# Padding a graph kernel's edge buckets to pairs of tiles, with two matmuls on zeros ahead of each load of source block numbers

## The chip, the cores and the metric

The kernel runs on one core of a Trainium2 chip. The metric is the device time in microseconds (us) of one execution. Seven things run side by side on the core: TensorE (PE in the profile, with its weight loads shown apart as PEld), VectorE (DVE), ScalarE (ACT), GpSimd (POOL), SyncE (SP, which here only issues transfers), and the 16 DMA engines. Each engine has its own instruction stream.
## What is computed

A stack of four graph layers over 3125 nodes and 100,000 edges, with a layer norm after each: two graph convolutions, two relational convolutions over 8 edge types, two passes of a tensor product whose weights come from a small network on 48 edge attributes, and one edge-conditioned convolution. Each of these seven passes has this shape:

```
msg = f(x[src], edge data)          # gather: rows of a node table by source number
out = zeros(nodes).at[dst].add(msg) # scatter: sums by destination number
```

For the two relational layers, for instance:

```
x_src = x[src]
for r in range(8):
    msg = msg + where(edge_type == r, x_src @ W[r], 0)
agg = segment_sum(msg * norm[:, None], dst, num_segments=num_nodes)
return agg + x @ root + bias
```

## The kernel before

**Gather and scatter are matmuls.** A node number is split into a block number (`HI` = 25 blocks) and a place in the block (`P` = 125). A tile is 128 edges (`EP`). All edges of one tile have their sources in the same block and their destinations in the same window of five blocks (`WIN`). So the rows of a tile's sources come from one matmul of a 0/1 matrix (`turned`, 128 x 128 bf16) with the columns of `parts` that belong to the tile's source block, and the sums come from one matmul of another 0/1 matrix (`od`) with the messages. Values are held in three bf16 parts, so a gather in the relational and edge passes is three matmuls a tile.

**Sorting.** For this the kernel first sorts the edges on the chip. There are 125 buckets (5 destination windows x 25 source blocks). It counts them (lines 812 to 835 on PE, 1241 to 1249 on DVE), rounds each count up to whole tiles, and rounds the tiles of a destination window up to a whole group of `G` = 8 tiles (lines 1259 to 1272). The number of groups is a constant of the program that covers the worst case: `SGROUPS` = 118 groups, or `ST` = 944 tiles, where 100,000 edges fill 782. Slots that no edge fills hold padding that adds nothing. Every edge's record (64 floats) is then moved to its slot with an indirect DMA (line 515).

**Numbers in registers.** The source block of each tile and the window of each group are written to the small tile `windows`. TensorE's sequencer reads them into registers: `source_values` (line 771) loads eight block numbers for a group, one for each tile, and `run_value` (line 777) loads one window number for a group. A matmul whose operand starts at `of[j] * width` needs its address computed from a register first; that is a register instruction of its own ahead of the matmul.

**Stages**, each a loop over groups of 8 tiles, two groups (s = 0, 1) a turn: preparation (the 0/1 matrices, the small network's hidden layer and the norms, stored to HBM; lines 876 to 928 on PE), and then the passes gcn1, gcn2, rel1, rel2, ten1, ten2 and edge. The five passes other than ten1 and ten2 are called the plain ones here.

**A plain pass.** PE does `gather(n + 2)` and then `scatter(n)` (lines 1051 to 1054). `gather` (937) waits for the 0/1 matrix and for a free PSUM bank (`found_taken`), loads the eight numbers and issues 8 matmuls of 48 columns (line 959, gcn) or 24 of 128 or 144 columns (line 965, rel and edge). `scatter` (969) waits for `spread_ready`, loads the window number, and issues 8 matmuls of 240 columns (line 996, gcn and rel) or 24 of 80 (line 991, edge). DVE turns what was gathered into messages (1457) and spreads the finished pieces (1488); ACT and POOL split the messages into three bf16 pieces (698 to 709 and 550 to 562). The scatter's 0/1 matrix `od` is made by DVE in gcn (1448) and by ACT in rel and edge (`hot_rows`, lines 630 and 633), which waits until the scatter of two groups earlier is done (`added`). In ten1 and ten2 the gather uses the window number and the scatter the eight source blocks.

## Time and profile before

| | us |
|---|---|
| median of 3 runs | 7317.0 (7310.99 to 7318.03) |
| the profiled execution | 7315.66 |
| its span, first to last instruction | 7312.8 |
| sorting and all before it | 1235 |
| preparation | 713 |
| gcn1, gcn2 | 507, 497 |
| rel1, rel2 | 755, 757 |
| ten1, ten2 | 875, 982 |
| edge | 797 |

The stages' ends were read from the matmuls on zeros that open and close the sums (lines 764 and 768); some 180 us lie in the short stretches between the passes. TensorE's matmuls are busy for 70% of the span, VectorE for 70%, ScalarE for 45% and GpSimd for 35%. No engine is busy throughout, so each stage has to be read by itself. An idle engine costs something only where the next work of the whole loop waits for it. The mean granted clock of TensorE is 0.667 of its full 2.4 GHz; the hardware grants either 1.0 (2.4 GHz) or 0.5 (1.2 GHz), and a mean between them is a mixture in time.

### The profile page before, as it was taken

Reading aid. Unit: us, or ns where it says so; the run is one execution under the profiler, and the core shown is the slowest. Engines: PE = TensorE matmul, PEld = TensorE weight load, DVE = VectorE, ACT = ScalarE, POOL = GpSimd, SP = SyncE. Lnnn points to the kernel's source line nnn. Section 1 sums busy time; section 2 is a strip of 40 time slices with the busy share of each in tenths; the row PEclk is TensorE's granted clock in tenths of the full one; section 3 lists DMA queues with packets and bytes.
Section 4 is the critical chain, followed back from the end, with each engine's and each line's share of the span. In section 5 each row is a group of like instructions: output and inputs, shape, how many; then the busy total and the mean of one; then the engine's idle time right before and its main releaser. Section 6 shows DMA issues by size and latency. Waiting matters only on the chain. (4 is left out here: it accounts for less than half of the span.)

```text
span 7312.8 us, 162460 instructions
## 1 busy us (share of the span) xinstructions
PE 5140.2 (70%) x43132; PEld 3425.8 (47%) x43133; DVE 5083.4 (70%) x8798; ACT 3276.3 (45%) x8343; POOL 2591.9 (35%) x3632
## 2 busy tenths in 40 slices
PE   4444445777666666677767777788878888867676
PEld 1222222444344444455545555555546666645555
DVE  8666665444688777555555555999989999965555
ACT  0433333333211111366656666555555555546665
POOL 1777776000133333111111111555544444411111
PEclk9667666888655555555555555777778888866666
DMA  4111112666544222111111111222211121112221
GB/s 186 49 47 48 49 48 69 207 208 207 157 123 123 79 62 63 36 42 40 41 32 42 40 41 40 60 63 63 63 53 55 55 56 57 55 30 44 45 44 38
DMA packets 482760, 522.83 MB, mean 71 GB/s; under 512 B 173289, under 2 KB 264551, under 8 KB 482728
## 3 DMA queue, kind: packets, MB, share of 16 engines
q1 hardware_dynamic: 425512, 418.85, 20.7%
q10 hardware_dynamic: 32128, 77.83, 3.1%
q0 software_dynamic: 25088, 25.74, 1.1%
q8 instruction: 18, 0.29, 0.0%
q14 instruction: 14, 0.11, 0.0%
HBM read 356.65 MB, written 165.58 MB: 71 GB/s over the span
## 5 line engine op out<-in xcount | busy, mean ns | idle before, releaser
L965 PE MATMUL ps<-parts,turned 128*128 x16992 | 1630.1, 258 | 382.0 <-issue 369.4
L630 ACT ACTIVATE od<-iota,lo_ring 128x128 bf16<-128x128 f32 x4720 | 1443.4, 388 | 885.1 <-PE ps L996 390.0
L965 PEld LDWEIGHTS ps<-parts,turned 128*128 128x128 bf16 x16992 | 1320.5, 112 | 870.3 <-issue 660.4
L552 POOL TENSOR_TENSOR rest<-message,pieces 128x128 f32<-128x128 f32 (+1 forms) x826 | 517.0, 626 | 2587.8 <-ACT pieces L705 2587.8
L996 PE MATMUL ps<-spr,od 128*128 128x240 bf16 x3776 | 818.1, 396 | 249.2 <-issue 183.5
L547 POOL TENSOR_TENSOR prod<-prod 128x640 f32<-128x640 f32 x472 | 690.0, 1462 | 853.6 <-DVE prod L1539 853.6
L515 POOL DMA_INDIRECT sorted_cells<-cell,row_at x784 | 823.5, 1050 | 398.4 <-issue 247.0
L1007 PE MATMUL ps<-wfc,hidden 49*128 49x320 f32 x3776 | 838.2, 568 | 79.8 <-DVE prod L1539 68.0
L1539 DVE TENSOR_TENSOR prod<-ps,chosen 128x640 f32<-128x640 f32 x944 | 733.6, 813 | 54.4 <-DVE tsum L1553 23.5
L1482 DVE TENSOR_TENSOR prod<-ps,region 128x1024 f32<-128x1024 f32 x236 | 288.9, 1224 | 663.2 <-PE ps L965 663.2
L705 ACT CAST pieces<-message 128x128 bf16<-128x128 f32 (+1 forms) x826 | 249.6, 302 | 1079.3 <-DVE message L1465 608.9
L996 PEld LDWEIGHTS ps<-spr,od 128*128 128x128 bf16 x3776 | 479.8, 138 | 453.1 <-issue 321.2
L1492 DVE TENSOR_TENSOR spr<-pieces,region 128x1920 bf16<-128x1920 bf16 x590 | 679.8, 1152 | 12.5 <-POOL pieces L557 11.1
L633 ACT ACTIVATE od<-od,ones 128x1024 bf16<-128x1024 bf16 x590 | 677.3, 1148 | 19.1
L847 PE MATMUL ps<-spr,turned 128*128 128x512 bf16 x588 | 287.1, 626 | 543.8 <-DVE od L1182 543.8
L709 ACT CAST pieces<-rest 128x128 bf16<-128x128 f32 (+1 forms) x826 | 255.4, 309 | 643.4 <-POOL rest L552 643.4
L630 ACT ACTIVATE meta<-iota,cell 128x128 bf16<-128x128 f32 x784 | 239.6, 388 | 653.3 <-DVE cell L1350 653.3
L1007 PEld LDWEIGHTS ps<-wfc,hidden 49*128 49x128 f32 x3776 | 396.2, 231 | 264.2 <-DVE prod L1539 155.6
L557 POOL TENSOR_TENSOR pieces<-rest,pieces 128x128 bf16<-128x128 f32 (+1 forms) x826 | 428.4, 519 | 241.5 <-ACT pieces L709 241.5
L1486 DVE TENSOR_REDUCE message<-prod 128x128 f32<-128x1024 f32 (+1 forms) x354 | 447.5, 1264 | 12.2
L959 PE MATMUL ps<-parts,turned 128*128 x1888 | 261.4, 219 | 204.6 <-issue 204.6
L1474 DVE TENSOR_TENSOR prod<-ps,ring_ea 128x432 f32<-128x432 f32 x354 | 175.4, 551 | 326.4 <-PE ps L965 326.4
(242 smaller groups left out, 6586.4 us busy)
## 6 DMA issues: line engine op xcount, KB each, us to landing
turned<-turned_src SPq DMA_DIRECT2D x472, 256.0 KB, 2.7
lo_wide<-lo_rows SPq DMA_DIRECT2D x236, 256.0 KB, 4.0
turned<-turned_dst SPq DMA_DIRECT2D x236, 256.0 KB, 2.7
hidden_all<-prod ACTq DMA_DIRECT2D x118, 384.0 KB, 3.6
hidden<-hidden_all SPq DMA_DIRECT2D x472, 96.0 KB, 2.3
sorted_cells<-blank ACTq DMA_DIRECT2D x2, 15104.0 KB, 70.4
cell<-sorted_cells SPq DMA_DIRECT2D x118, 256.0 KB, 4.3
turned_dst<-turned SPq DMA_DIRECT2D x118, 256.0 KB, 4.4
```

The costliest lines, as they stand in the source:

```text
L515: pool.indirect_dma_start(sorted_cells, bass.IndirectOffsetOnAxis(ap=row_at[:, s, j:j + 1], axis=0), cell[:, s, j, :], None).then_inc(move ...
L547: T.tensor_tensor(of[:, :, :, 0:ni // 2], of[:, :, :, 0:ni // 2], of[:, :, :, ni // 2:ni], ALU.add).then_inc(q.halved, 1)
L552: T.tensor_tensor(rest[:, s, :, 0:width], message[:, s, :, 0:width], pieces[:, s, :, 0:width], ALU.subtract).then_inc(q.rest_ready, 1)
L557: T.tensor_tensor(pieces[:, s, :, 2 * width:3 * width], rest[:, s, :, 0:width], pieces[:, s, :, width:2 * width], ALU.subtract).then_inc(q ...
L630: last = A.activation(to[:, j, :], iota[:, 0:EP], ACT.Abs, bias=lo(j), scale=-1.0)
L633: return A.activation(to, to, ACT.Relu, bias=ones[:, 0:1], scale=-1.0).then_inc(done, 1)
L965: last = M.matmul(o, lhs, view[:, part, bass.ds(of[j] * width, width)], start=part == 0, stop=part == PARTS - 1)
L996: last = M.matmul(banks(4, 7)[:, bass.ds(of[j] * WSTRIDE, WIN * WIDE)], lhs, spr[:, s, j, :], start=False, stop=False, skip_group_check=True)
L1007: last = M.matmul(bank(2 + 2 * (u % 2) + v)[:, 0:W2], hidden[rows, s, u * EP:(u + 1) * EP], wfc2[n][rows, :], start=True, stop=True)
L1486: V.tensor_reduce(to, wide, X, ALU.add).then_inc(q.message_ready, 1)
L1492: V.tensor_tensor(spr[:, s, :, :].rearrange("p g (h n two) -> p g h n two", h=WIN, two=2), bc(pieces[:, s, :, 0:WIDE].rearrange("p g (n tw ...
L1539: V.tensor_tensor(prod[:, 2 * u:2 * u + 2, :].rearrange("p g (j i) -> p g j i", i=ni), ps[:, b:b + 2, 0:W2].rearrange("p g (j i) -> p g j ...
```

## The change

Buckets are rounded up to pairs of tiles (`PAIR` = 256 edges) in place of single tiles, and a destination window to whole groups of four pairs (`GP` = 4). Two neighbouring tiles 2k and 2k + 1 of a group then always share their source block, so `source_values` loads four numbers for eight tiles, in the plain passes' gathers and in the scatters of ten1 and ten2. Since a bucket now wastes up to 255 slots, the constants grow: (100000 + 125 x 255) // 256 + 5 x 3 = 530 pairs, `SGROUPS` = 132 (from 118) and `ST` = 1056 (from 944). Every loop over sorted groups runs 132 times.

In the gathers of the five plain passes, two matmuls of 128 x 512 on zeros (`FILL` = 2) are issued into PSUM bank 7 after the two waits and ahead of the load of the numbers. No sum uses bank 7 in these passes.

To make room in SBUF, `cell` and `blank` now share the memory of `mixed`, and `hidden` is half as large. Loop order is the same.

```diff
-SGROUPS = 2 * -(-((EDGES + BUCKETS * (EP - 1)) // EP + WIN * (G - 1)) // (2 * G))
+PAIR = 2 * EP
+GP = G // 2
+SPAIRS = (EDGES + BUCKETS * (PAIR - 1)) // PAIR + WIN * (GP - 1)
+SGROUPS = 2 * -(-(SPAIRS // GP) // 2)
+FILL = 2
...
-        cell = sb("cell", [EP, 2, G, CELL])
-        mixed = sb("mixed", [P, HI, EDGE_COLS])
+        mixed_flat = sb("mixed", [EP, HI * EDGE_COLS])
+        mixed = mixed_flat[0:P, :].rearrange("p (h c) -> p h c", h=HI)
+        cell = mixed_flat[:, 0:2 * G * CELL].rearrange("p (s g c) -> p s g c", s=2, g=G)
-        hidden = sb("hidden", [EP, 2, G * EP])
+        hidden = sb("hidden", [EP, 2, G // 2 * EP])
...
             def source_values(i, s):
                 _, values = nc.values_load_multi_w_load_instructions(
-                    windows[0:1, 0, group_of(2 * i + s)], engines=[mybir.EngineType.PE], min_val=0, max_val=HI - 1,
+                    windows[0:1, 0, bass.ds((2 * i + s) * GP, GP)], engines=[mybir.EngineType.PE], min_val=0, max_val=HI - 1,
-                return values
+                return [values[j // 2] for j in range(G)]
...
                     pe.wait_ge(q.found_taken, earlier[name] + 2 * i + s + 1)
+                    if not tensor:
+                        for _ in range(FILL):
+                            M.matmul(bank(7), zb[:, 0:EP], zb, start=True, stop=True)
                     of = [run_value(i, s)] * G if tensor else source_values(i, s)
...
-            ts(x_t, bank(2)[:, 0:EP], float(EP - 1), 1.0 / EP, ALU.add, ALU.mult)
+            ts(x_t, bank(2)[:, 0:EP], float(PAIR - 1), 1.0 / PAIR, ALU.add, ALU.mult)
...
-            ts(run_pad, run, float(G - 1), 1.0 / G, ALU.add, ALU.mult)
+            ts(run_pad, run, float(GP - 1), 1.0 / GP, ALU.add, ALU.mult)
-            stt(run, run_over, float(G), run, ALU.mult, ALU.subtract)
+            stt(run, run_over, float(GP), run, ALU.mult, ALU.subtract)
-            ts(first, first, float(EP), None, ALU.mult)
+            ts(first, first, float(PAIR), None, ALU.mult)
```

How PE's instructions stand is read from the two programs. An `ISA` row is a register instruction of the sequencer, mostly an address for the matmul behind it. First the gather of rel1, for the first two tiles of a group, before:

```order
420 L772 TENSOR_LOAD windows [waits typed_found_taken,typed_turned_in0]
421 L965 ISA
422 L965 MATMUL ps<-parts,turned 128x128
423 L965 ISA
424 L965 MATMUL ps<-parts,turned 128x128
425 L965 ISA
426 L965 MATMUL ps<-parts,turned 128x128
427 L965 ISA
428 L965 MATMUL ps<-parts,turned 128x128
429 L965 ISA
430 L965 MATMUL ps<-parts,turned 128x128
431 L965 ISA
```

and the same place in the changed kernel, where lines 950, 777 and 973 are the matmuls on zeros, the load and the gather's matmuls:

```order
372 L950 MATMUL ps<-zeros 128x512 [waits typed_found_taken,typed_turned_in0]
373 L950 MATMUL ps<-zeros 128x512
374 L777 TENSOR_LOAD windows
375 L973 ISA
376 L973 MATMUL ps<-parts,turned 128x128
377 L973 ISA
378 L973 MATMUL ps<-parts,turned 128x128
379 L973 ISA
380 L973 MATMUL ps<-parts,turned 128x128 x4
381 L973 ISA
```

Each of the three address computations (one a bf16 part) now serves two tiles, so the second tile's three matmuls follow with nothing between them: 12 register instructions for 24 matmuls, where there were 24. The waits moved from the load to the first matmul on zeros.

The second place is the turn from a scatter to the next gather inside the loop of rel1, before:

```order
572 L975 REGISTER_ALU [waits typed_spread_ready]
573 L778 ISA [waits typed_onehot_ready]
574 L778 TENSOR_LOAD windows
575 L996 ISA
576 L996 MATMUL ps<-spr,od 128x240 x8
577 L942 REGISTER_ALU [waits typed_turned_in1]
578 L772 ISA [waits typed_found_taken]
579 L772 TENSOR_LOAD windows
580 L965 ISA
581 L965 MATMUL ps<-parts,turned 128x128
```

and in the changed kernel:

```order
458 L983 REGISTER_ALU [waits typed_spread_ready]
459 L783 ISA [waits typed_onehot_ready]
460 L783 TENSOR_LOAD windows
461 L1004 ISA
462 L1004 MATMUL ps<-spr,od 128x240 x8
463 L947 REGISTER_ALU [waits typed_turned_in1]
464 L950 MATMUL ps<-zeros 128x512 [waits typed_found_taken]
465 L950 MATMUL ps<-zeros 128x512
466 L777 ISA
467 L777 TENSOR_LOAD windows
468 L973 ISA
```

The scatter and its load of one number stand as they were; the matmuls on zeros stand between the scatter's eight matmuls and the load.

## Rows read from the trace of the kernel before

**Rows 1.** The page: TensorE's granted clock in 40 slices, tenths of full speed.

```profile
PEclk9667666888655555555555555777778888866666
```

**Rows 2.** Table by stage: stretch, us, busy us (x count) by engine, clock, DMA.

```profile
core 0: us, PE busy (x) PEld busy (x) DVE busy (x) ACT busy (x) POOL busy (x), PEclk, DMA share, GB/s
...
1235.00:1948.00 713.00, 510.93 (x5433) 323.34 (x5432) 307.47 (x976) 238.38 (x356) 59.78 (x126) 0.82 0.64 197
1948.00:2455.00 507.00, 340.42 (x1892) 220.33 (x1891) 416.30 (x708) 70.27 (x236) 190.36 (x236) 0.50 0.41 122
...
2472.00:2969.00 497.00, 342.70 (x1893) 221.05 (x1894) 351.63 (x591) 70.26 (x236) 195.41 (x238) 0.50 0.22 62
...
3013.00:3768.00 755.00, 583.52 (x3782) 412.39 (x3779) 414.17 (x354) 477.87 (x1289) 119.59 (x354) 0.53 0.15 41
...
4578.00:5453.00 875.00, 725.00 (x7556) 483.95 (x7556) 814.79 (x1418) 509.88 (x1290) 517.34 (x590) 0.78 0.22 62
...
5472.00:6454.00 982.00, 837.02 (x10384) 599.78 (x10385) 944.00 (x1418) 490.81 (x1289) 442.36 (x590) 0.81 0.20 55
...
6506.00:7303.00 797.00, 560.91 (x5666) 449.93 (x5666) 460.85 (x591) 477.86 (x1289) 118.32 (x352) 0.66 0.22 43
```

**Rows 3.** PE in order of time, rel1: start, us, what, count, idle before.

```profile
3304.24 3.27 PE L965 MATMUL ps<-parts,turned 128*128 x24 [1.03 <-issue]
3308.06 1.78 PE L996 MATMUL ps<-spr,od 128*128 128x240 bf16 x8 [0.55 <-issue]
3310.38 3.21 PE L965 MATMUL ps<-parts,turned 128*128 x24 [0.54 <-issue]
3314.10 1.78 PE L996 MATMUL ps<-spr,od 128*128 128x240 bf16 x8 [0.51 <-ACT od L633]
3316.95 3.25 PE L965 MATMUL ps<-parts,turned 128*128 x24 [1.07 <-issue]
```

**Rows 4.** Line 772, loads of eight numbers: count, ns min/median/max.

```profile
L772 PEldq TENSOR_LOAD <-windows x826: 1917/1928/2328, 1948.5 to 7286.6; - x166
```

**Rows 5.** Line 778, loads of one number, likewise.

```profile
L778 PEldq TENSOR_LOAD <-windows x944: 283/293/772, 1258.1 to 7300.3; - x189
```

**Rows 6.** Line 965, its matmuls and register instructions, likewise.

```profile
L965 PE MATMUL ps<-parts,turned x16992: 188/268/300, 3014.8 to 7291.6; 128*128 x200
L965 PEldq FUSED_REGOPS  x9558: 46/46/60, 3014.7 to 7291.5; - x200
```

**Rows 7.** PE early on, at clock 1.0: two on zeros, eight of 128 columns.

```profile
141.41 0.59 PE L768 MATMUL ps<-zeros 128*128 128x512 bf16 x2
...
145.40 0.61 PE L833 MATMUL ps<-turned,ones_b 128*128 128x128 bf16 x8
```

**Rows 8.** Line 768, matmuls on zeros, ns min/median/max.

```profile
L768 PE MATMUL ps<-zeros x20: 379/632/634, 141.4 to 7302.3; 128*128 128x512 bf16 x20
```

**Rows 9.** PE in order of time, two on zeros at clock 0.5.

```profile
1235.10 1.05 PE L768 MATMUL ps<-zeros 128*128 128x512 bf16 x2
```

**Rows 10.** ACT in order of time, the same stretch of rel1.

```profile
3309.94 2.45 ACT L630 ACTIVATE od<-iota,lo_ring 128x128 bf16<-128x128 f32 x8 [1.97 <-PE ps L996]
...
3314.30 0.30 ACT L709 CAST pieces<-rest 128x128 bf16<-128x128 f32 x1 [0.54 <-POOL rest L552]
```

**Rows 11.** Waits in rel1: who for whom, us in total, times, longest.

```profile
ACT od L630 <- PE ps L996: 195.5, 116, 3.7
```

**Rows 12.** Waits in gcn1.

```profile
DVE chosen L1462 <- PE ps L959: 62.9, 117, 2.4
```

**Rows 13.** Waits in gcn2.

```profile
DVE chosen L1462 <- PE ps L959: 115.4, 118, 2.5
```

**Rows 14.** Waits in edge.

```profile
ACT od L630 <- PE ps L991: 236.9, 116, 3.3
```

**Rows 15.** PE in order of time, edge.

```profile
6806.59 3.22 PE L965 MATMUL ps<-parts,turned 128*128 x24 [1.20 <-issue]
6810.35 1.70 PE L991 MATMUL ps<-spr,od 128*128 128x80 bf16 x24 [0.54 <-issue]
```

More of the change, by code:

```diff
@@ L141, in gnn_kernel @@
         iota_b = sb("iota_b", [EP, 256], bf16)
-        windows = sb("windows", [1, 2, EP * G], u16)
+        windows = sb("windows", [1, 2, SGROUPS * GP], u16)
         window_of = sb("window_of", [EP, 2, G], u16)
@@ L162, in gnn_kernel @@
         tau_i = lo_wide[:, :, :].rearrange("p s c -> p (s c)").bitcast(i32)[:, 512:512 + G]
-        blank = sb("blank", [EP, 8, CELL])
+        blank = mixed_flat[:, 2 * G * CELL:2 * G * CELL + 8 * CELL].rearrange("p (q c) -> p q c", q=8)
         counted = scratch.bitcast(bf16)[:, 0:2 * G * C_ALL].rearrange("p (s g c) -> p s g c", s=2, g=G)
@@ L354, in _ @@
             sp.wait_ge(windows_out, 16)
-            sp.dma_start(windows[:, :, :], windows_of.unsqueeze(0)).then_inc(windows_in, 16)
+            sp.dma_start(windows[:, :, :], windows_of[:, 0:SGROUPS * GP].unsqueeze(0)).then_inc(windows_in, 16)
             for s in range(2):
@@ L772, in source_values @@
                 _, values = nc.values_load_multi_w_load_instructions(
-                    windows[0:1, 0, group_of(2 * i + s)], engines=[mybir.EngineType.PE], min_val=0, max_val=HI - 1,
+                    windows[0:1, 0, bass.ds((2 * i + s) * GP, GP)], engines=[mybir.EngineType.PE], min_val=0, max_val=HI - 1,
                     skip_runtime_bounds_check_because="the window numbers are made on the chip and clamped there")
-                return values
+                return [values[j // 2] for j in range(G)]
             def run_value(i, s):
                 _, values = nc.values_load_multi_w_load_instructions(
-                    windows[0:1, 1, bass.ds((2 * i + s) * G, 1)], engines=[mybir.EngineType.PE], min_val=0,
+                    windows[0:1, 1, bass.ds((2 * i + s) * GP, 1)], engines=[mybir.EngineType.PE], min_val=0,
                     max_val=WIN - 1,
```

## The prediction

> **What bounds the kernel now.** I read the granted clock of the page first, then the table by stage, then the waits of each stage, and last PE, ACT and the register loads in order of time. The question for each stage is what one group of 8 tiles costs and who sets that, because the change adds 14 groups to 118 everywhere and takes work from PE's sequencer in some places only.
>
> Divided by 118 groups, the stages cost [rows 2]: preparation 6.0 us, gcn1 4.30, gcn2 4.21, rel1 and rel2 6.40, ten1 7.4, ten2 8.3, edge 6.75.
>
> In rel1 PE sets the pace, though its array is not full. Gathers start 6.14 and 6.57 us apart [rows 3]; ACT waits for PE's scatter for 195.5 us in all [rows 11]. In each group PE has two gaps that nothing but its own issue explains, 0.5 to 1.1 us each [rows 3]. They are the sequencer's: a load of eight numbers takes 1.928 us [rows 4], a load of one 0.293 [rows 5]. The spread of the eight-number load is small (1.917 to 1.928, min to median), whatever the array is doing, and it starts while the scatter's matmuls are still running: 1.93 us end just ahead of the gather at 3310.38, so the load began at about 3308.3, inside the scatter of 3308.06 to 3309.84 [rows 3, 4]. The load overlaps with queued matmuls and does not wait for them. Inside the gather the 24 matmuls are (3.21 - 0.29) / 23 = 0.127 us apart, a register instruction ahead of each [rows 3, 6]. Edge looks the same, with ACT waiting 236.9 us [rows 14, 15]. In gcn1 and gcn2 it is DVE that waits for the gather, 62.9 and 115.4 us [rows 12, 13]. ten1 and ten2 are DVE's: busy 815 of 875 and 944 of 982 us [rows 2]. Preparation moves 197 GB/s with the DMA engines at 0.64, the highest of any stage [rows 2].
>
> **What the padding costs.** Fourteen more groups at today's price, in the stages where PE's sequencer is not the limit: preparation at most 14 x 6.04 = 85, and 80 since its loop is a little shorter than the stage; ten1 14 x 7.3 = +102; ten2 14 x 8.3 = +116. The scatters of ten1 and ten2 also load four numbers in place of eight, but DVE is busy 93 and 96% there, so I take nothing for that (at most its idle 60 and 38 us, of which most is the start and end of the stage). The longer blank fill at the start ends well before the first record is moved, and a few arrays of 1056 columns in place of 944 add 3. Together +301.
>
> **What the plain passes save.** From one number to eight a load grows by (1.928 - 0.293) / 7 = 0.234 us a number [rows 4, 5], so four take 0.293 + 3 x 0.234 = 0.99 us: 0.93 less. In rel and edge 12 of 24 address steps go. Matmuls of 128 columns with none between were 0.056 us apart ((0.61 - 0.22) / 7, with 0.22 as one matmul's own length) [rows 7], so each step gone frees at least 0.127 - 0.056 = 0.07, together 0.85 and up to 1.2 if the sequencer is faster still. I take 0.9. In gcn 4 of 8 go, 0.3.
>
> PE's sequencer would then need 6.40 - 0.93 - 0.90 = 4.57 us a group in rel, 6.75 - 1.83 = 4.92 in edge, and 4.21 - 1.23 = 2.98 in gcn2, if the matmuls on zeros cost it nothing.
>
> **What is late next.** Three others come into question.
> ACT: in rel its chain from the start of the 0/1 matrix to the end of the last cast is 3309.94 to 3314.60, 4.66 us [rows 10]; the stage without ACT's wait gives (755 - 195.5) / 118 = 4.74 [rows 2, 11], and edge (797 - 236.9) / 118 = 4.75 [rows 2, 14].
> DVE: gcn1 (507 - 62.9) / 118 = 3.76, gcn2 (497 - 115.4) / 118 = 3.23 [rows 2, 12, 13].
> The array: two matmuls on zeros take 1.05 us at clock 0.5, of which 0.63 is the second one's own length, so they are 0.42 apart and the pair occupies the array for 0.85 us; at 1.0 it is 0.59 - 0.38 = 0.21, or 0.43 the pair [rows 7 to 9]. That is 0.82 and 0.41 ns a column. Then at 0.5 a group of rel needs 8 x 240 columns 1.57, zeros 0.85, 24 x 128 columns 2.53: 4.95 us; at 1.0 it needs 0.80 + 0.43 + 1.34 = 2.6. Edge: 24 x 80 columns 1.58, zeros 0.85, 24 x 144 columns 2.85: 5.3; at 1.0 2.7. gcn: 1.57 + 0.85 + 8 x 48 columns 0.32 = 2.7; at 1.0 1.4.
>
> **The matmuls on zeros.** They stand behind the scatter's matmuls and run while the load of 0.99 us runs. At 0.5 the scatter began 0.25 us before the load, so 1.57 + 0.85 - 0.25 - 0.99 = 1.2 us of array time is still ahead of the gather when its numbers are there. The array becomes the limit at 0.5 and none at 1.0. Their cover is the load and ACT's 4.7 us; if that cover is gone they cost up to 0.85 a group. Today the clock is 0.53 in rel, 0.50 in gcn and 0.66 in edge, while preparation, ten1 and ten2 had 0.82, 0.78 and 0.81 [rows 1, 2]; with the zeros the array of rel would be busy without a break at 0.5, so I expect a mixture there. Between 4.7 (ACT) and 5.0 to 5.1 (array at 0.5, with a little friction) I take 4.9 for rel; for edge, between 4.75 and 5.4, 5.0; for gcn2, DVE's 3.23 plus small gaps, 3.4; for gcn1 3.85.
>
> The Trainium skill ("TensorE: Matmul & The Clock Gate", on what is actually happening) says that the halved clock is the default and that sustained activity of the array releases it. The rows agree that there are two levels and that denser stages have the higher; by that rule alone the zeros would hold the full clock in all five passes, and the sum would be that of the second case below.
>
> **The sum**, in us of the span, new groups x 132 less the stage now: rel1 and rel2 4.9 x 132 = 647, -108 and -110; edge 660, -137; gcn2 449, -48; gcn1 508, +1. With +301 that is -101. The profiled execution had a span of 7312.8 and a time of 7315.7, 1.3 below the median of 7317.0, so the median goes to about **7216**.
>
> **The rivals.**
> *Full clock everywhere.* ACT and DVE set all five passes: rel 4.7 (620), edge 4.75 (627), gcn2 3.25 (429), gcn1 3.76 (496). Sum -135 - 137 - 170 - 68 - 11 + 301 = -220: **7097**. For it: preparation ran at 0.82 with PE busy 72% [rows 2]. Against: rel is at 0.53 with PE busy 77%, by the same count.
> *Half clock stays.* The array at 0.5 sets rel at 5.1 (673) and edge at 5.4 (713), gcn as forecast: -82 - 84 - 84 - 48 + 1 + 301 = +4, **7321**. For it: rel's clock of 0.53 and gcn's of 0.50 now.
> *The zeros land on PE's chain* (slower). If the array's backlog of 0.85 us a group delays the gather's first matmul and nothing behind makes it good, because the scatter and DVE's next step hang on that gather, rel costs 4.57 + 0.85 = 5.42 (715), edge 5.77 (762), gcn2 3.83 (506), gcn1, by 4.30 - 1.23 + 0.85, 3.92 (517): -40 - 42 - 35 + 9 + 10 + 301 = +203, **7520**. For it: gather and scatter alternate strictly on PE. Against: the load ran beside the scatter's matmuls [rows 3, 4]. The forecast's gain of 101 is spread over 660 gathers, so it decides at 0.15 us: if each pair of zeros costs the loop that much more than I allow, nothing is won.
> *The load does not get shorter* with four numbers, being two fixed prices: PE's sequencer keeps the 0.93 us and sets rel at 5.50 (726), edge at 5.85 (772), gcn2 at 3.91 (516) and gcn1 at 4.0 (528): -29 - 31 - 25 + 19 + 21 + 301 = +256, **7573**. Two lengths of load are all that the trace has, so it can't be ruled out; the padding would be bare cost.
>
> **How the numbers follow.** Forecast 48 in 100; full clock 17; half clock stays 16; zeros on the chain 12; load not shorter 3; anything else 4, most of it above. The forecast's own range, 0.1 us a group either way in rel and edge and 0.15 in gcn, with 30 for the stages that only grow, is 7130 to 7300. For 8 in 10 the range has to take in full clock and half clock and part of the way to the chain case: 7070 to 7390. A measurement of this kernel can tell about 0.2% (15 us) from no change. Faster by more than that: the forecast, full clock, and a third of half clock, 0.70. Within it: most of the rest of half clock, 0.08. Slower: 0.22.
>
> **What would show it.** Loads of four numbers of 0.99 us, and loads of one as before. Pairs of tiles in the gather: three matmuls about 0.125 apart and three at 0.107 or less. Stages of about 793 (preparation), 508, 449, 647, 647, 977, 1098 and 660 us. In rel and edge the wait of ACT for the scatter down from 1.7 and 2.0 us a group to a few tenths; a clock clearly above 0.53 in rel. DVE's wait for the gather in gcn2 nearly gone. If the clock in rel stays near 0.5 and gathers come every 5.0 us or more, it is the third case or the fourth; if the array idles after the zeros and yet the period is above 5, the fourth. I would be wrong altogether if ten1, ten2 or preparation grew by more than 12%, which the changed pitch of the rows in HBM could do to the transfers; the trace of before has only the one pitch.

## The result, and the profile after

The changed kernel takes 7062.0 us (median of 4 runs, 7057.12 to 7065.8) beside 7317.5 for the kernel before (7310.99 to 7324.41): a ratio of 0.965, 95% interval 0.9634 to 0.9667. That is 154 us less than the 7216 forecast and 8 us below the low end of the range. The profiled execution took 7059.06 us.

The page of the kernel after, its first line and the granted clock in 40 slices, as in [rows 1]:

```profile
span 7057.2 us, 175667 instructions
PEclk9677676888878889899989997777778888887999
```

The table by stage of the kernel after, in the order preparation, gcn1, gcn2, rel1, rel2, ten1, ten2, edge, as in [rows 2]:

```profile
core 0: us, PE busy (x) PEld busy (x) DVE busy (x) ACT busy (x) POOL busy (x), PEclk, DMA share, GB/s
1234.80:2025.00 790.20, 564.89 (x6074) 360.70 (x6074) 343.10 (x1087) 268.76 (x398) 63.72 (x140) 0.84 0.66 199
2025.00:2514.50 489.50, 330.09 (x2380) 189.35 (x2382) 454.08 (x792) 78.59 (x264) 213.12 (x264) 0.84 0.49 141
2532.00:2949.50 417.50, 271.45 (x2380) 179.96 (x2380) 381.51 (x659) 78.59 (x264) 218.07 (x266) 0.98 0.29 83
2992.00:3614.00 622.00, 428.95 (x4427) 317.60 (x4494) 464.36 (x397) 528.73 (x1443) 133.16 (x396) 0.99 0.20 56
3652.00:4273.50 621.50, 428.16 (x4427) 315.88 (x4494) 464.04 (x397) 530.00 (x1444) 133.21 (x396) 0.99 0.20 56
4288.50:5258.50 970.00, 804.48 (x8451) 501.76 (x8452) 906.82 (x1584) 565.13 (x1443) 578.39 (x660) 0.76 0.22 63
5277.50:6373.00 1095.50, 904.31 (x11617) 623.06 (x11618) 1056.17 (x1586) 549.39 (x1443) 494.90 (x660) 0.80 0.19 55
6424.00:7047.00 623.00, 443.05 (x6535) 343.24 (x6602) 520.29 (x660) 528.84 (x1443) 131.97 (x394) 0.97 0.31 62
```

Beside the stages of before and the forecast:

| stage, us | before | forecast | after | after less forecast |
|---|---|---|---|---|
| preparation | 713 | 793 | 790 | -3 |
| gcn1 | 507 | 508 | 489.5 | -18.5 |
| gcn2 | 497 | 449 | 417.5 | -31.5 |
| rel1, rel2 | 755, 757 | 647 each | 622, 621.5 | -50.5 |
| ten1 | 875 | 977 | 970 | -7 |
| ten2 | 982 | 1098 | 1095.5 | -2.5 |
| edge | 797 | 660 | 623 | -37 |
| the rest of the span | | +3 | -2 | -5 |

The three stages that only grow came out within 1%. Most of the miss lies in the five plain passes: 137.5 of the 155 us by which the span is shorter than forecast.

The register loads of the kernel after (count, ns min/median/max), of four numbers and of one, and the matmuls on zeros:

```profile
L777 PEldq TENSOR_LOAD <-windows x924: 983/994/1398, 2025.8 to 7032.1; - x185
L783 PEldq TENSOR_LOAD <-windows x1056: 282/292/1735, 1256.7 to 7044.7; - x176
L950 PE MATMUL ps<-zeros x1121: 378/379/635, 2026.2 to 7032.7; 128*128 128x512 bf16 x187
```

Four numbers take 0.994 us where 0.99 was forecast from the lengths for one and eight [rows 4, 5]. Of the matmuls on zeros most ran in 0.378 us, their length at full clock [rows 8].

Waits in rel1 of the kernel after (who for whom, us in total, times, longest), which answer to [rows 11]; in rows of waits, `PE ps L1004 <- DVE spr L1500` says that TensorE's matmuls of line 1004 waited for DVE to write `spr` in line 1500:

```profile
PE ps L1004 <- DVE spr L1500: 154.6, 130, 3.4
DVE spr L1500 <- POOL pieces L562: 143.5, 129, 3.4
ACT pieces L714 <- POOL rest L557: 71.9, 132, 0.5
DVE prod L1490 <- PE ps L973: 6.3, 4, 4.9
```

ACT waited 195.5 us for PE's scatter before; no such wait is left. PE now waits 1.2 us a group for DVE's spread, which waits for GpSimd, which waits for ACT's second cast. ACT itself has one short wait in a group, for GpSimd's remainder, 71.9 / 132 = 0.54 us. Its busy time and that wait make (528.7 + 71.9) / 132 = 4.55 of the 4.71 us a group.

PE in order of time in rel1 of the kernel after (start, us, what, count, idle before), which answers to [rows 3]:

```profile
3305.22 0.99 PE L1004 MATMUL ps<-spr,od 128*128 128x240 bf16 x8 [1.28 <-DVE spr L1500]
3306.05 0.59 PE L950 MATMUL ps<-zeros 128*128 128x512 bf16 x2
3307.13 1.80 PE L973 MATMUL ps<-parts,turned 128*128 x24 [0.49 <-issue]
3310.01 0.99 PE L1004 MATMUL ps<-spr,od 128*128 128x240 bf16 x8 [1.08 <-DVE spr L1500]
```

ACT in the same stretch, which answers to [rows 10]:

```profile
3302.39 0.30 ACT L714 CAST pieces<-rest 128x128 bf16<-128x128 f32 x1 [0.55 <-POOL rest L557]
3302.75 2.45 ACT L635 ACTIVATE od<-iota,lo_ring 128x128 bf16<-128x128 f32 x8
3305.23 1.15 ACT L638 ACTIVATE od<-od,ones 128x1024 bf16<-128x1024 bf16 x1
3306.29 0.28 ACT L710 CAST pieces<-message 128x128 bf16<-128x128 f32 x1
3307.12 0.30 ACT L714 CAST pieces<-rest 128x128 bf16<-128x128 f32 x1 [0.55 <-POOL rest L557]
```

The gather fell from 3.21 us [rows 3] to 1.80, and from one second cast to the next ACT takes 4.73 us with a single gap of 0.55. The pace has gone from PE's sequencer to ACT. That is the picture that the forecast had at its floor of 4.7 us, without the share of half clock that it put on top.

### The profile page after: what moved, and what is told of

It is laid out like the page before. It is cut to its first block and busy times, and to the rows that moved or that the text cites. A ratio compares the mean times of both kernels' runs of the same rounds, so it can differ in the third digit from the quotient of the medians.

```text
span 7057.2 us, 175667 instructions
## 1 busy us (share of the span) xinstructions
PE 4829.9 (68%) x49031; PEld 3133.1 (44%) x49241; DVE 5551.5 (79%) x9554; ACT 3590.1 (51%) x9211; POOL 2796.3 (40%) x3968
## 5 line engine op out<-in xcount | busy, mean ns | idle before, releaser
L635 ACT ACTIVATE od<-iota,lo_ring 128x128 bf16<-128x128 f32 x5280 | 1613.7, 388 | 78.2 <-PE ps L994 59.7
L973 PE MATMUL ps<-parts,turned 128*128 x19008 | 1298.6, 230 | 120.7 <-issue 118.4
L973 PEld LDWEIGHTS ps<-parts,turned 128*128 128x128 bf16 x19008 | 1118.3, 111 | 569.4 <-issue 495.1
L1015 PE MATMUL ps<-wfc,hidden 49*128 49x320 f32 x4224 | 970.4, 579 | 278.7 <-DVE prod L1547 275.1
L1500 DVE TENSOR_TENSOR spr<-pieces,region 128x1920 bf16<-128x1920 bf16 x660 | 764.2, 1158 | 358.4 <-POOL pieces L562 356.1
L520 POOL DMA_INDIRECT sorted_cells<-mixed,row_at x784 | 823.7, 1051 | 397.7 <-issue 246.9
L1004 PE MATMUL ps<-spr,od 128*128 128x240 bf16 x4224 | 557.0, 278 | 489.0 <-DVE spr L1500 425.1
L1015 PEld LDWEIGHTS ps<-wfc,hidden 49*128 49x128 f32 x4224 | 432.6, 233 | 528.7 <-DVE prod L1547 436.5
L1004 PEld LDWEIGHTS ps<-spr,od 128*128 128x128 bf16 x4224 | 384.3, 101 | 590.5 <-issue 563.9
L635 ACT ACTIVATE meta<-iota,mixed 128x128 bf16<-128x128 f32 x784 | 239.6, 388 | 653.0 <-DVE mixed L1358 653.0
L1559 DVE TENSOR_REDUCE message<-prod 128x64 f32<-128x512 f32 (+1 forms) x528 | 389.7, 738 | 1.6 <-POOL prod L552 1.6
L950 PE MATMUL ps<-zeros 128*128 128x512 bf16 x1121 | 372.3, 401 | 20.0 <-DMA turned<-turned_src 6.7
```

What stands on the lines that cost most here:

```text
L520: pool.indirect_dma_start(sorted_cells, bass.IndirectOffsetOnAxis(ap=row_at[:, s, j:j + 1], axis=0), cell[:, s, j, :], None).then_inc(move ...
L635: last = A.activation(to[:, j, :], iota[:, 0:EP], ACT.Abs, bias=lo(j), scale=-1.0)
L973: last = M.matmul(o, lhs, view[:, part, bass.ds(of[j] * width, width)], start=part == 0, stop=part == PARTS - 1)
L1004: last = M.matmul(banks(4, 7)[:, bass.ds(of[j] * WSTRIDE, WIN * WIDE)], lhs, spr[:, s, j, :], start=False, stop=False, skip_group_check=True)
L1015: last = M.matmul(bank(2 + 2 * (u % 2) + v)[:, 0:W2], hidden[rows, s, u * EP:(u + 1) * EP], wfc2[n][rows, :], start=True, stop=True)
L1500: V.tensor_tensor(spr[:, s, :, :].rearrange("p g (h n two) -> p g h n two", h=WIN, two=2), bc(pieces[:, s, :, 0:WIDE].rearrange("p g (n tw ...
```

## The experiments

Four questions: what the parts of the change are worth; whether the clock carries any of it; what the matmuls on zeros cost; and whether ACT really sets the pace now. Times are medians; each ratio is to the kernel before on the same chip. The stretches of the tables were cut by hand and miss up to 4 us of some stages.

**Without the matmuls on zeros.** The changed kernel with

```diff
-FILL = 2
+FILL = 0
```

> The changed kernel without the two matmuls on zeros; all else as changed. Theory (cover): after the change ACT (4.7 us a group in rel and edge) and DVE (3.2 and 3.7 in gcn2 and gcn1) set the plain passes, and the array has room even at half clock: rel 1.57 + 2.53 = 4.1 us a group. The clock of the plain passes falls back to 0.5 to 0.7 and the time hardly moves: 7040 to 7100 us. Rival (the clock carries the gain): at half clock a scatter is 0.8 and a gather 1.2 us longer on the way from one group's sums to the next one's, rel and edge go back to about 5.0 us a group and gcn grows by 0.2: 7062 + 3 x 132 x 0.3 + 2 x 132 x 0.2 = 7230 us or more.

Measured: 7082.1 us, 0.9685 (0.9669 to 0.9702). The clock of gcn is back at half; that of rel and edge is not, against the expectation. Table by stage of this kernel: gcn1, gcn2, rel1, edge:

```profile
2029.00:2515.00 486.00, 318.15 (x2106) 202.53 (x2104) 453.50 (x791) 78.59 (x264) 213.39 (x264) 0.50 0.49 143
2536.00:2950.00 414.00, 297.76 (x2107) 203.91 (x2105) 381.60 (x659) 78.58 (x264) 218.74 (x266) 0.50 0.29 84
2996.00:3614.00 618.00, 400.35 (x4221) 314.73 (x4220) 466.23 (x396) 528.70 (x1443) 133.62 (x396) 0.93 0.20 56
6426.00:7063.00 637.00, 437.93 (x6313) 385.51 (x6312) 514.09 (x660) 529.66 (x1443) 132.47 (x394) 0.89 0.31 60
```

Measured from the matmuls on zeros that open a stage to those that close it, gcn2 takes 417.5 us at clock 0.50 here and 418.3 at 0.98 in the kernel after: the array's clock is worth nothing there. rel reaches 0.93 with no zeros at all and has the same length, 621.1 for 621.9 us; the padding alone, below, with the same matmuls in 857 us, has 0.53. Only edge is longer, 639.5 for 623.3 us. So the zeros are worth 20 of the 256 us. No run has rel at half clock with the rest of the change, so what the clock would be worth there is not shown.

**The matmuls on zeros alone.** The kernel before with

```diff
+FILL = 2
...
                     pe.wait_ge(q.found_taken, earlier[name] + 2 * i + s + 1)
+                    if not tensor:
+                        for _ in range(FILL):
+                            M.matmul(bank(7), zb[:, 0:EP], zb, start=True, stop=True)
```

> The kernel before with the two matmuls on zeros ahead of each load of eight numbers in the plain passes; 118 groups, 24 address steps a gather. Theory (cover): PE's sequencer still sets these passes (load 1.93 us, steps 0.127 us apart), so a full clock buys little: clock of the plain passes 0.9 or more, time 7250 to 7330 us. Rival (the clock carries the gain): rel falls from 6.4 us a group by the 0.8 us that the scatter gets shorter, edge likewise, gcn by 0.5: 7317 - 118 x (3 x 0.8 + 2 x 0.5) = 6920 us.

Measured: 7319.3 us (10 runs), 1.0006 (0.9997 to 1.0016). Table by stage of this kernel, rel1 and edge:

```profile
3017.00:3770.00 753.00, 588.87 (x3947) 409.01 (x4004) 414.25 (x354) 477.89 (x1289) 119.58 (x354) 0.80 0.14 41
6513.00:7303.00 790.00, 583.34 (x5818) 420.39 (x5877) 461.01 (x591) 477.91 (x1289) 118.35 (x352) 0.86 0.22 43
```

The clock rose from 0.53 to 0.80 in rel1 and from 0.66 to 0.86 in edge [rows 2], short of the 0.9 expected, and the stages took 753 for 755 and 790 for 797 us. Two gathers of its rel1 in order of time:

```profile
3308.64 3.17 PE L969 MATMUL ps<-parts,turned 128*128 x24 [0.32 <-issue]
...
3314.72 3.17 PE L969 MATMUL ps<-parts,turned 128*128 x24 [0.91 <-issue]
```

Behind the zeros the array still stands idle for its sequencer, 0.32 and 0.91 us, and the gathers start 6.08 us apart (6.14 and 6.57 in the kernel before [rows 3]). So the zeros don't eat up what the faster scatter frees: a faster array gave nothing while the sequencer set the pace.

**The padding alone.** The changed kernel without zeros, in which each tile again has a number of its own: the four numbers are loaded twice, and odd tiles take theirs from the second load, so that eight numbers are loaded and all 24 address steps stand.

```diff
-FILL = 2
+FILL = 0
...
+                twice = [nc.values_load_multi_w_load_instructions(
...
+                    for _ in range(2)]
-                return [values[j // 2] for j in range(G)]
+                return [twice[j % 2][j // 2] for j in range(G)]
```

> Pairs and 132 groups, but no zeros, and the four numbers are loaded twice into registers of their own, the second set used for odd tiles: eight numbers and one address step for each matmul, as before. The bare price of the padding. Theory: every stage from preparation on costs what it did a group: 5887 us in 118 groups become 6585, so 7317 + 698 - 10 = about 8005 us (two loads of four have a start of 0.06 us more each), within 7960 to 8080. Rival (padding tiles are cheaper, or transfers suffer from the new row pitch): below 7900, or above 8100.

Measured: 8080.1 us, 1.1053 (1.1034 to 1.1071), at the upper end of what was expected. Table by stage of this kernel, rel1:

```profile
3233.00:4090.00 857.00, 650.85 (x4219) 460.36 (x4217) 463.41 (x396) 534.95 (x1443) 133.61 (x396) 0.53 0.14 40
```

That is 6.49 us for each of 132 groups, where before had 6.40 for each of 118; a second load of four is a little dearer than four more numbers in one. This kernel costs 763 us more than the one before. An estimate of the padding's own part is 14 of 118 groups in all the stages of [rows 2], 5883 x 14 / 118 = 698 us; the rest I put down to the second load, which was not measured apart. The short load with the shared addresses then gives 998 back (8080 to 7082).

**Eight numbers loaded, four used.** The changed kernel, its `windows` longer by four numbers, with

```diff
-                    windows[0:1, 0, bass.ds((2 * i + s) * GP, GP)], engines=[mybir.EngineType.PE], min_val=0, max_val=HI - 1,
+                    windows[0:1, 0, bass.ds((2 * i + s) * GP, 2 * GP)], engines=[mybir.EngineType.PE], min_val=0, max_val=HI - 1,
```

> The changed kernel with zeros and shared addresses, but each load of source blocks brings eight numbers, of which four are used: 1.93 us in place of 0.99. Theory (the sequencer's time is what was saved, half of it by the load): PE's sequencer sets the plain passes again, rel at 5.2 to 5.5 us a group, edge 5.4 to 5.8, gcn2 3.9, gcn1 4.0: 7400 to 7520 us. Rival (the load hides behind the scatter, and only the address steps counted): 7062 to 7150 us.

Measured: 7298.2 us (10 runs), 0.9979 (0.9969 to 0.9988). This lies between the two expectations: the load counts, but for less than I gave it. Table by stage of this kernel, rel1, edge:

```profile
3113.00:3757.00 644.00, 427.56 (x4419) 316.08 (x4484) 463.50 (x396) 530.06 (x1443) 133.69 (x396) 0.99 0.19 54
6600.00:7282.00 682.00, 445.42 (x6511) 343.90 (x6577) 515.61 (x660) 534.92 (x1443) 132.51 (x394) 0.97 0.28 56
```

Waits in its rel1:

```profile
DVE prod L1490 <- PE ps L973: 172.0, 131, 5.3
```

DVE waits for the gather in all but one group, so PE sets the pace, at 644 / 132 = 4.88 us a group. Take the longer load off (0.93) and PE would need about 3.95 in rel with the change in full, an estimate, since no run shows PE at its own pace there; the forecast had 4.57.

**The 24 address steps back, the load still short.** The changed kernel, with the address of each odd tile computed by another formula, so that it isn't shared:

```diff
+                    def column(j, width):
+                        if tensor or j % 2 == 0:
+                            return of[j] * width
+                        return (of[j] + of[j]) * (width // 2)
...
-                                 last = M.matmul(o, lhs, view[:, part, bass.ds(of[j] * width, width)],
+                                 last = M.matmul(o, lhs, view[:, part, bass.ds(column(j, width), width)],
```

> The changed kernel with four numbers a load and zeros, but the address of every odd tile is computed anew from the same register by another formula: 24 address steps for 24 matmuls (8 for 8 in gcn), as before. Together with the run that loads eight numbers this splits the gain. Theory (a step gone frees its whole 0.127 us, because a matmul without one costs the sequencer nothing): rel 4.87 - 0.93 + 12 x 0.127 = 5.46 us a group, edge 5.75, gcn2 3.3, gcn1 3.75; 7062 + 132 x (0.77 + 0.77 + 1.05 + 0.15 + 0.07) = 7430 us. Rival (my forecast's price, 0.07 us a step): rel 4.8, edge 5.1, gcn as it is: 7062 + 132 x 0.6 = 7140 us.

Measured: 7446.5 us, 1.0181 (1.0165 to 1.0197). Table by stage of this kernel, rel1:

```profile
3020.00:3747.00 727.00, 620.69 (x4486) 432.02 (x4487) 463.55 (x396) 532.74 (x1443) 133.38 (x396) 0.90 0.17 48
```

and one of its gathers, at full clock:

```profile
3303.54 3.22 PE L979 MATMUL ps<-parts,turned 128*128 x24 [0.46 <-issue]
```

This is close to the theory's 7430. At a clock of 0.90 rel1 still takes 727 / 132 = 5.51 us a group, and the gather 3.22 us, where it took 3.21 at 0.53 [rows 3] and takes 1.80 with shared addresses. Against PE's 3.95 the 12 steps cost (5.51 - 3.95) / 12 = 0.13 us each. Against the padding alone, whose load is 0.93 us or more longer, rel1 is 6.49 - 5.51 = 0.98 shorter, as the loads say. Undone singly, the load costs 236 us and the address steps 385; together they are worth 998 (in kernels without zeros). The two don't add up to that, because with both in, ACT sets the pace in rel and edge and DVE in gcn, and the first part of each undoing is hidden behind them: in rel 4.71 - 3.95 = 0.76 us a group.

**Eight matmuls on zeros.** The changed kernel with

```diff
-FILL = 2
+FILL = 8
```

> The changed kernel with eight matmuls on zeros ahead of each load in place of two: at full clock 8 x 0.216 = 1.73 us of array time a gather. Where do they stop being free? Theory (cover: ACT's 4.7 and DVE's 3.1 to 3.7 us): the array needs 0.82 + 1.73 + 1.34 = 3.9 us in rel, 4.1 in edge, 2.8 in gcn, all below the stage's pace, so 7062 to 7110 us. Rival (the zeros land on PE's chain, scatter to next gather): six more cost 1.3 us a group less the load's 0.99 that they run beside, so 0.5 or more in five passes: 7062 + 660 x 0.5 = 7390 us.

Measured: 7066.4 us, 0.9663 (0.9648 to 0.9677). Table by stage of this kernel, rel1:

```profile
2998.00:3618.00 620.00, 538.38 (x5275) 384.12 (x5273) 475.19 (x396) 528.72 (x1443) 133.30 (x396) 0.99 0.20 56
```

Eight in place of two cost 4 us in all, less than the spread of either kernel's runs (8.7 and 7.2 us). At full clock and behind ACT's pace the array takes up this work almost for nothing. That is the opposite of the rival in which the backlog lands on PE's chain.

**Zeros in edge alone.** Since only edge seemed to gain by them:

```diff
-                    if not tensor:
+                    if name == "edge":
```

> The changed kernel with the matmuls on zeros in the edge pass alone. Without any of them the edge pass was 16 us longer, rel and gcn no longer by over 1 us, though gcn fell to clock 0.50. Theory (only edge needs them, since its array at half clock is the fullest, 4.4 us of 4.7): 7060 to 7070 us, clock of gcn 0.50 and of rel 0.93. Rival (they act through the clock that the next stage inherits): 7075 us or more.

Measured: 7108.4 us, 0.972 (0.9707 to 0.9733), well above what the theory gave and above the 7082 with no zeros anywhere. The rival's number (7075 or more) fits; its reason, a clock that the next stage inherits, is not tested by this run. The six executions fall in two: the profiled one took 7059.15, the other five 7101.87 to 7119.93. To see a long one the same kernel was profiled once more:

> The kernel with zeros in the edge pass alone once more, for the profile. Its profiled execution took 7059 us, its five timed ones 7102 to 7120, so some stage has a longer form that the first profile did not catch. Theory (rel, at clock 0.93 without zeros, sometimes stays at half clock, where PE's chain is longer than ACT's 4.7 us): 7100 to 7120 us here, with rel1 or rel2 at over 4.75 us a group and a clock under 0.9. Rival (gcn, at 0.50, is what varies): rel at 4.68, gcn1 or gcn2 longer by some 50 us in all.

Measured: 7104.7 us, a long one. Both expectations failed: rel and gcn are as in the short one, and the edge pass itself differs. rel1 has a clock of 0.93 and gcn2 one of 0.50 in both. Table of stretches of the long execution: the whole edge pass, an early stretch of it, and a later one:

```profile
6426.00:7091.00 665.00, 497.48 (x6581) 399.40 (x6582) 512.71 (x661) 533.31 (x1443) 132.05 (x394) 0.87 0.29 58
6500.00:6580.00 80.00, 57.21 (x865) 43.39 (x862) 68.35 (x87) 69.53 (x191) 17.04 (x51) 1.00 0.32 63
6600.00:6900.00 300.00, 229.06 (x2926) 186.53 (x2926) 226.47 (x295) 238.53 (x643) 59.15 (x177) 0.84 0.29 58
```

and the later stretch of the short one:

```profile
6600.00:6900.00 300.00, 213.90 (x3232) 162.21 (x3229) 254.80 (x323) 260.18 (x711) 65.13 (x195) 1.00 0.32 64
```

In one and the same execution edge runs at first at full clock and 4.6 us a group (5 operations of DVE a group: 87 / 5 groups in 80 us), and then at 0.84 and 5.1 us a group (295 / 5 groups in 300 us). The short one keeps to 4.6 and clock 1.00 from 6500 us on.

What the lower clock does there stands in the long execution's rows in order of time, from the later stretch:

```profile
6706.01 3.07 PE L973 MATMUL ps<-parts,turned 128*128 x24 [0.74 <-issue]
...
6709.22 1.49 DVE L1482 TENSOR_TENSOR prod<-ps,ring_ea 128x432 f32<-128x432 f32 x3 [2.47 <-PE ps L973]
...
6710.61 1.82 PE L973 MATMUL ps<-parts,turned 128*128 x24 [0.20 <-issue]
...
6716.29 3.07 PE L973 MATMUL ps<-parts,turned 128*128 x24 [0.73 <-issue]
```

Every second gather takes 3.07 us in place of 1.82, DVE waits 2.47 us for it, and two groups take 10.28 us, 5.14 each. From 6600 to 6900 us DVE waits 71.5 us for gathers in the long execution and 5.0 in the short one. So a half clock does cost time in edge, about 0.5 us a group, and by these waits it does so through the chain from the gather to DVE, while the array itself is not full.

**Zeros in edge and one other kind of pass.**

```diff
-                    if not tensor:
+                    if name in ("rel1", "rel2", "edge"):
```

> The changed kernel with zeros in rel1, rel2 and edge, none in gcn1 and gcn2. Theory (rel varies without zeros; gcn is DVE's and does not care for the clock): 7055 to 7070 us in every execution, gcn at clock 0.50 and 3.14 and 3.68 us a group. Rival (gcn varies without zeros): 7100 us or more in most executions.

Measured: 7060.8 us (7059.34 to 7066.69), 0.9652 (0.9635 to 0.9668). And with `("gcn1", "gcn2", "edge")` in that place:

> The changed kernel with zeros in gcn1, gcn2 and edge, none in rel1 and rel2. Theory (rel varies without zeros): 7090 to 7120 us in most executions, rel at clock 0.93 or less. Rival (gcn varies without zeros): 7055 to 7070 us in every execution.

Measured: 7064.2 us (7059.86 to 7065.89), 0.9653 (0.9637 to 0.9669). Either is enough for the short form of edge in four runs of four, so zeros are not needed in any one pass ahead of it. I had expected the gcn kernel to be long at times, by a theory that rel has to run at full clock ahead of edge; its rel has 0.92, as the long one's has 0.93, so that theory is gone. gcn2 takes 414 us in both kernels, at clock 0.50 in the first and 0.98 in the second.

**ACT's order.** If ACT sets the pace in rel and edge, then filling its wait for GpSimd between the two casts must shorten them. Two of the eight steps that build the next group's 0/1 matrix go in between:

```diff
+                EARLY = 2
...
-                with act.Fori(0, SSTEPS) as i:
-                    for s in range(2):
-                        if own:
-                            onehots(i, s)
-                        first(i, s)
-                        second(i, s)
+                def one(i, s, following):
+                    first(i, s)
+                    if following:
+                        hot_start(*following)
+                    second(i, s)
+                    if following:
+                        hot_finish(*following)
```

`hot_start` makes the first `EARLY` steps of the next group's matrix, after the wait for the scatter that last read that buffer, and `hot_finish` the others.

> The changed kernel with another order on ACT in rel1, rel2 and edge: the first two of the eight steps that make the next group's 0/1 matrix stand between the two casts, where ACT waits 0.55 us a group for GpSimd. Theory (ACT's chain of 4.7 us now sets these passes): 4.25 to 4.45 us a group there, 7062 - 3 x 132 x 0.35 = 6925 us, within 6890 to 6990. Rival (the chain gather, message, pieces, spread, scatter over two groups sets them as much as ACT does): no gain, 7040 to 7080 us.

Measured: 7031.6 us, 0.9612 (0.9598 to 0.9627): a gain of 30 us on the change, well under what the theory gave and over what the rival did. From the opening to the closing matmuls on zeros, rel1 fell from 4.71 to 4.59 us a group and edge from 4.72 to 4.70. In order of time, rel1 of this kernel:

```profile
3302.58 0.99 PE L1036 MATMUL ps<-spr,od 128*128 128x240 bf16 x8 [0.80 <-DVE spr L1532]
...
3303.67 0.69 ACT L709 ACTIVATE od<-iota,lo_ring 128x128 bf16<-128x128 f32 x2 [0.51 <-PE ps L1036]
...
3304.27 0.28 ACT L730 CAST pieces<-rest 128x128 bf16<-128x128 f32 x1
...
3304.63 0.43 POOL L562 TENSOR_TENSOR pieces<-rest,pieces 128x128 bf16<-128x128 f32 x1 [0.95 <-ACT pieces L730]
...
3305.21 1.16 DVE L1532 TENSOR_TENSOR spr<-pieces,region 128x1920 bf16<-128x1920 bf16 x1 [0.78 <-POOL pieces L562]
...
3307.09 0.99 PE L1036 MATMUL ps<-spr,od 128*128 128x240 bf16 x8 [1.25 <-DVE spr L1532]
```

A ring: the scatter ends, the two early steps may begin, the second cast stands behind them, then GpSimd, DVE's spread and the next scatter, 4.51 us from one scatter to the next. Each early step on it costs 0.3 us or more. So the last kernel has one:

```diff
-                EARLY = 2
+                EARLY = 1
```

> The other order on ACT with one early step in place of two (rel1, rel2, edge). With two early steps rel took 4.56 us a group and a ring showed: end of a scatter, two early steps 0.69, second cast 0.28, GpSimd 0.43, DVE's spread 1.16, load, scatter 0.99, with waits between them 4.51. Theory (that ring sets the pace): one step less takes 0.3 us from the ring, and ACT's own chain of 4.66 - 0.31 = 4.35 is then about equal to it: rel and edge at 4.3 to 4.45 us, 7031 - 132 x (2 x 0.2 + 0.3) = 6940, within 6910 to 6980 us. Rival (ACT gains only what it hides of its 0.55 us wait, so one step hides less than two): 7035 to 7060 us.

Measured: **6933.5 us** (6929.01 to 6934.85), 0.948 (0.9464 to 0.9496), where the theory's middle was 6940. rel takes 4.34 us a group and edge 4.48, measured in the same way. Waits in rel1 of this kernel:

```profile
PE ps L1036 <- DVE spr L1532: 65.2, 65, 1.0
DVE spr L1532 <- POOL pieces L562: 65.0, 129, 0.7
```

DVE's wait for GpSimd in rel1 fell from 143.5 to 65.0 us. This version beats both kernels: 5.2% below the kernel before and 1.8% below the change.

## Why the prediction missed, point by point

**The cost of the padding: right.** Preparation +77, ten1 +95, ten2 +114 us, for +80, +102 and +116. The padding costs more than that total, though: with the plain passes at their old price it is 698 us by the estimate above, and 763 in the kernel that loads twice. The short load and the shared addresses earned 998 against the latter.

**The load: right to a hundredth.** 0.994 us for four numbers, forecast 0.99, and linear between one and eight. The rival of a load that gets no shorter is out.

**The address steps: under-sized.** I gave a step that goes 0.07 us, as the difference between matmuls with a step between them and matmuls without, and took 0.9 us for the 12. Putting them back cost 0.13 each, the whole spacing in the gather; 12 of them are 1.5 us in rel. So PE's sequencer needs some 3.95 us, not the 4.57 that I worked out. In the kernel after, this size is hidden behind ACT and changed the total little; it is why the rivals about PE's chain had more room before they could bite than I thought.

**The floors of ACT and DVE: right.** ACT 4.7 in rel and 4.75 in edge, for a measured 4.71 and 4.72; DVE 3.76 and 3.23 in gcn, for 3.71 and 3.16.

**The step that failed** is the one after them: "Between 4.7 (ACT) and 5.0 to 5.1 (array at 0.5, with a little friction) I take 4.9 for rel; for edge, between 4.75 and 5.4, 5.0", and gcn2 at 3.4 and gcn1 at 3.85, above floors that I had just read. Against the 4.7, 4.75, 3.25 and 3.76 of the case "full clock everywhere", those additions make 119 of the 137.5 us missed in the plain passes; the other 18 lie in gcn, whose floors had been read too high. In rel and edge the additions rested on a mixture of the two clock levels, and the clock there is 0.99 and 0.97, with ACT setting the pace at 4.71 and 4.72. In gcn they were "small gaps" on top of DVE's floor; the runs show none, at a clock of 0.98 or 0.50.

The picture behind them was not wrong in kind. Where edge did run at a mixture of the levels with the zeros in it, in the long execution, it took 5.1 us a group, for the 5.0 forecast. But there the array isn't full (matmuls are busy for 229 of 300 us): what costs time is a single gather at half clock that DVE waits for. By sums of the array's work alone, edge without zeros, 1.58 + 2.85 = 4.4 us at half clock, would fit inside ACT's 4.75, and yet it lost 16 us at a clock of 0.89. The like sum for rel, 1.57 + 2.53 = 4.1 us, is therefore no proof that rel would keep its pace at half clock; at 0.93 it did.

Two readings under the forecast were off without moving it much. "Denser stages have the higher" clock does not hold of the rows by busy share: rel was busy 77% at 0.53, preparation 72% at 0.82 [rows 2]. And not all the gaps of PE in rel were its sequencer's: the gap of 0.51 at 3314.10 is a wait for ACT [rows 3].

**The rivals.** "Full clock everywhere" gave 7097, with rel 620, edge 627, gcn2 429, gcn1 496; measured 622, 623, 417.5 and 489.5. It was the case that came true, by its numbers, and had 17 chances in 100. Its heading tells more than the runs bear out, however: the zeros and the clock that they bring are worth 20 us, 16 of them in edge, and the ten runs of the zeros alone show that a higher clock can be worth nothing. The Trainium skill ("TensorE: Matmul & The Clock Gate", on what is actually happening) has it that the halved clock is the default and that activity of the array releases it. The rows agree for gcn2, at 0.98 with the zeros and 0.50 without; why edge in one execution fell from 1.00 to 0.84 with the same work in each turn, they don't show. "Half clock stays" is out by the clock. "The zeros land on PE's chain" is out by the eight zeros that cost 4 us, at full clock; at half clock it was not tested.

**The range** ended at 7070 because I let it reach 27 us below the sum of the floors' case, while preparation, ten1, ten2 and the rest were 18 us shorter than forecast and gcn 18 shorter than that case had it. For gcn the floors had been read as the stage less DVE's wait, over 118 groups. DVE's busy time a group then fell from 3.53 to 3.44 us in gcn1 and from 2.98 to 2.89 in gcn2 (416.3 and 351.6 over 118, 454.1 and 381.5 over 132), though its longest instructions kept their lengths (1.16 and 0.69 us). A floor read by taking a wait off a stage was 0.05 to 0.07 us a group too high; why, no run shows. Small as this is, it was all on one side.

**What stays open.** Why edge has two forms with the zeros in edge alone, and what sets off the fall to 0.84 after some 150 us of the pass (20-us stretches read 1.00 up to 6580 us and 0.83 from there on). With no zeros at all edge has 0.88 to 0.91 throughout. It never came in the 16 executions of the changed kernel, of eight zeros, and of the two with zeros in edge and one other kind of pass, to judge by their times, but the runs do not show which property of what comes ahead matters. The ring with one early step still has its load of the window number (0.29 us) between the spread and the scatter, since TensorE waits for the spread before it loads; loading ahead of that wait was not tried.

## What to carry to other kernels

When a change takes the bound away from an engine, read the next engine's floor (its stage less its wait for the old bound, over the number of turns), and forecast that floor unless a row shows work that stands in its way; before adding a share of another limit, ask whether its conditions (here the zeros and the half clock) will hold together in this very kernel. And look for what waits for a slowed instruction; a sum of the engine's work does not show it. Padding that looks like pure cost can pay when it shortens the sequencer's work on the bounding chain: here one register number cost 0.23 us and one address step 0.13 us of TensorE's time in each group, however fast the array was. And once another engine is the bound, look at once for the wait inside its chain: moving a single 0.3 us instruction into it was worth as much as 128 us, while moving two lengthened another ring and was worth 30.

## What the runs showed of the hardware that I had not expected

- Matmuls with a register instruction ahead of each are 0.13 us apart whatever the clock (24 of them in 3.21 us in a pass at 0.53 [rows 3] and in 3.22 with the steps put back, at full clock), and dropping that instruction frees all of it where the sequencer is the limit (5.51 against about 3.95 us in rel for 12 of them), not the difference to the array's own pace.
- Where ACT or DVE set the pace, at full clock, the array took six more matmuls of 512 columns a group for 4 us over 660 gathers.
- In edge the granted clock can fall from 1.00 to 0.84 in the middle of a loop whose work is the same in each turn, and a group grows from 4.6 to 5.1 us; in the first profile of the same kernel it did not.
